# Projections of keys and values as whole 128x128 matmuls in place of four column tiles, in a cross-attention and expert kernel

## What was changed

Each unit of keys uses all 128 columns of the array in one matmul in place of four matmuls of 32 columns; so do the 16 extra columns of the third chunk. Each chunk of values does the same, but for the last chunk of a batch, which keeps four column tiles, because one of them takes other weights. The columns that are streamed, the PSUM bank, the semaphores and the order of the units stay.

```diff
@@ unit_k
-                for ct in range(4):
-                    r = slice(32 * ct, 32 * ct + 32)
-                    m = pe.matmul(key[r, 0:whole], sh.wk[:, 0, g, r], w[:, 0:whole], start=True, stop=True)
+                m = pe.matmul(key[:, 0:whole], sh.wk[:, 0, g, :], w[:, 0:whole], start=True, stop=True)
                 if c == 2:
-                    for ct in range(4):
-                        r = slice(32 * ct, 32 * ct + 32)
-                        m = pe.matmul(key[r, DOFF:DOFF + DCA], sh.wk[:, 1, g, r], w[:, DOFF:DOFF + DCA], start=True, stop=True)
+                    m = pe.matmul(key[:, DOFF:DOFF + DCA], sh.wk[:, 1, g, :], w[:, DOFF:DOFF + DCA], start=True, stop=True)
                 m.then_inc(key_full, 1)
@@ unit_v
                 for t in (2 * k, 2 * k + 1):
+                    if t < KT - 1:
+                        m = pe.matmul(key[:, (t % 2) * D:(t % 2 + 1) * D], yT[n.b % 3][:, t * 128:(t + 1) * 128], sh.wv[0][:], start=True, stop=True)
+                        continue
                     for ct in range(4):
                         dca = t == KT - 1 and ct == 3
                         m = pe.matmul(key[32 * ct:32 * ct + 32, (t % 2) * D:(t % 2 + 1) * D],
```

## The program it belongs to

```python
y_dca = y[:, -16:, :]; y_main = y[:, :-16, :]             # y: 32 x 1500 x 128
kv_dca = (y_dca @ Wkv_dca + bkv_dca).reshape(b, 16, 2, H, HD)
k_dca = _ln(kv_dca[:, :, 0], kn_dca_w, kn_dca_b); v_dca = kv_dca[:, :, 1]
q = _ln((x @ Wq + bq).reshape(b, 56, H, HD), qn_w, qn_b)
kv = concatenate([y_main @ Wk + bk, y_main @ Wv + bv], -1).reshape(b, 1484, H, 2 * HD)
k = _ln(kv[..., :HD], kn_w, kn_b); v = kv[..., HD:]
ctx = _attn(q, k, v) + _attn(q, k_dca, v_dca)
x = x + ctx @ Wo + bo                                      # then the expert layer
```

## Baseline

| what | value |
|---|---|
| median of 3 runs | 1441.77 us (1436.72 to 1444.98) |
| the profiled execution's own time, its span | 1443.68 us, 1441.9 us |
| mean granted TensorE clock | 0.967 of full speed |
| TensorE matmuls busy | 1378.0 us (96%) |
| VectorE, ScalarE, GpSimd busy | 848.5 us (59%), 721.9 us (50%), 513.0 us (36%) |
| from 120 to 1000 us of the span: TensorE busy | 877.98 of 880 us, granted clock 1.00 |
| there: VectorE, ScalarE, GpSimd busy | 596.46, 536.43, 394.25 us |
| `unit_k` matmuls (L429), whole span | 199.0 us busy, 1536 records |
| `unit_v` matmuls (L442), whole span | 202.6 us busy, 3008 records |

### Profiler output for the unedited kernel

One profiled execution on the slowest core, in us unless ns is written; L12 is line 12 of the kernel. 1 busy time (PEld: TensorE's weight loads), 2 busy tenths in 40 slices (PEclk: granted clock), 3 DMA queues, 4 the chain that ended last, 5 costly groups with the idle time before them and its releaser, 6 DMA issues. The chain is left out here.

```text
span 1441.9 us, 65483 instructions
## 1 busy us (share of the span) xinstructions
PE 1378.0 (96%) x29992; PEld 935.7 (65%) x29999; DVE 848.5 (59%) x1391; ACT 721.9 (50%) x1098; POOL 513.0 (36%) x682
## 2 busy tenths in 40 slices
PE   4899999999999999999999999999998999999969
PEld 2436766777666666667766666667666776456428
DVE  6567676666666776666676666776665324412431
ACT  2526666666666666665666666666564424100013
POOL 2334444444444444444444444444442112000000
PEclk9989999999999999999999999999999867999989
DMA  6133333333333333333333334333313048000341
GB/s 130 36 89 72 68 68 73 79 73 70 74 81 84 72 67 68 68 69 77 78 69 69 72 73 93 71 68 68 67 47 111 3 120 182 1 0 21 105 121 52
DMA packets 250386, 104.87 MB, mean 73 GB/s; under 512 B 210240, under 2 KB 241792, under 8 KB 250112
## 3 DMA queue, kind: packets, MB, share of 16 engines
q1 hardware_dynamic: 244730, 96.29, 29.9%
q10 hardware_dynamic: 5382, 4.40, 1.1%
HBM read 95.73 MB, written 4.91 MB: 70 GB/s over the span
## 5 line engine op out<-in xcount | busy, mean ns | idle before, releaser
L708 ACT ACTIVATE a_pt<-score 128x896 f32<-128x896 f32 x384 | 352.3, 918 | 256.1 <-PE score L485 131.0
L485 PE MATMUL score<-a_q_max,a_kT 32*128 32x112 f32 x6144 | 447.9, 284 | 2.1 <-ACT a_pt L708 1.4
L466 PE MATMUL wide<-a_kT,a_q_cur 32*112 32x512 f32 (+1 forms) x1536 | 419.4, 622 | 7.8 <-ACT a_pt L708 6.0
L912 DVE TENSOR_REDUCE a_m_part<-wide 112x2 f32<-112x1024 f32 x256 | 312.5, 1221 | 178.6 <-PE wide L466 174.3
L485 PEld LDWEIGHTS score<-a_q_max,a_kT 32*128 32x128 f32 x6144 | 379.1, 189 | 4.2 <-ACT a_pt L708 4.0
L787 POOL TENSOR_TENSOR a_sq<-kc 128x512 f32<-128x512 f32 x192 | 217.2, 1131 | 349.8 <-ACT kc L722 281.8
L540 PE MATMUL acc<-a_pt,a_v 128*32 128x56 f32 x12288 | 236.0, 218 | 2.3 <-issue 2.2
L466 PEld LDWEIGHTS wide<-a_kT,a_q_cur 32*112 32x112 f32 x1536 | 105.5, 170 | 181.1 <-issue 151.5
L914 DVE TENSOR_REDUCE a_m_part<-wide 112x2 f32<-112x920 f32 x128 | 142.6, 1114 | 124.4 <-PE wide L475 124.4
L540 PEld LDWEIGHTS acc<-a_pt,a_v 128*32 128x32 f32 x12288 | 177.4, 111 | 46.8 <-issue 4.4
L442 PE MATMUL key<-wv,a_yT 128*32 128x256 f32 x3008 | 202.6, 382 | 0.0
(11 more groups left out here) (243 smaller groups left out, 1668.7 us busy)
## 6 DMA issues: line engine op xcount, KB each, us to landing
a_r_wide<-a_r_rows SPq DMA_DIRECT2D x256, 175.8 KB
y<-in_ctx_dram SPq DMA_DIRECT2D x128, 184.0 KB
w_up<-in_Wg_dram SPq DMA_DIRECT2D x12, 352.0 KB
w_up<-in_Wu_dram SPq DMA_DIRECT2D x12, 352.0 KB
w_down<-in_Wd_dram SPq DMA_DIRECT2D x12, 352.0 KB
a_r_rows<-a_r SPq DMA_DIRECT2D x96, 23.2 KB, 1.7
y<-in_ctx_dram SPq DMA_DIRECT2D x128, 1.5 KB
y<-in_ctx_dram SPq DMA_DIRECT2D x128, 2.0 KB
```

The source lines that it names most:

```text
L466: m = pe.matmul(ps[0:PR, j % 2, 0:w], q_cur[n.par][r, g, :], kT[n.par][g][r, c * BANK:c * BANK + w], start=True, stop=True)
L485: m = pe.matmul(score[:, j % 2, k * PR:(k + 1) * PR], kT[it.par][g][r, t * 128:(t + 1) * 128], q_max[g][r, 0, :], start=True, stop=(t < KT ...
L708: act.activation(pt[e % 2][:].rearrange("p j k q -> p j (k q)"), score[:, :, 0:4 * PR], ACT.Exp).then_inc(probs_done, 1)
L912: ins = dve.tensor_reduce(m_part[g][0:PR, pairs, c], ps[0:PR], AX.X, ALU.max)
```

## Expected

The prediction took TensorE to bound the kernel where the change acts. Switches of tile shape added 46 and about 6 us, a cheaper way out returned 11, summing to +41 us: 1483 us, range 1455 to 1508.

## On the chip

The kernel now needs 5.8% more time.

The changed kernel takes 1524.12 us (median of 4 runs, 1515.13 to 1529.36) beside 1442.83 us for the kernel before (4 runs). The ratio is 1.0579, with a 95% interval of 1.0536 to 1.0621: 81.3 us slower. The profiled execution has a span of 1513.3 us at a mean granted clock of 0.973, where the one before had 1441.9 us at 0.967. The two spans are 71 us apart, less than the medians, as the clock was higher in the later one; span times clock puts them 78 us apart (an estimate).

The account below looks back on a forecast made before the run.

Parts of the forecast that it names:

- What bounds the kernel: From 120 to 1000 us TensorE is busy 877.98 of 880 us, so its own order's cost goes straight into the time.
- No gain inside a unit: Projection unit: four column tiles already run side by side, 0.86 us like a whole 128x128 matmul, so nothing to gain.
- An extra change of shape in each step: Between `pv` and the projection: one added switch to the whole array, 384 x 0.12 = 46 us.
- The rival: In the follow-up runs: whole float32 matmuls are dearer by wider weight loads, +47 us for values alone; no chance given.
- The time of a whole unit: Projection unit: 0.86 us of streaming, plus the switch of tile shape behind it, 0.12 to 0.14 us for column tiles.
- the way out of the whole array: Behind the projection unit: estimated 0.03 us cheaper than leaving column tiles, within bounds of 0 and 0.12; 11 us back.
- 64 further changes: Tiled half of the last value unit and variances behind another unit: 64 added switches, about 6 us.
- The strongest case for a faster kernel: 0.12 us is four tiles' staggered finish; about 350 units save 0.1 us each, about 1407 us; faster by over 0.5%: 0.07.

## Review

### Why the direction was right and the size half of what it is

The kernel took 81 us longer because TensorE, which has no idle time in the attention (880.00 of 880 us busy), now changes tile shape once more in each of nearly all 384 steps. That change is paid twice: the product of probabilities and values ahead of the projection unit takes 0.53 us in place of 0.42, and the unit itself takes 1.06 us in place of 0.98. The forecast counted the first cost and left out the second.

**What bounds the kernel: right.** The forecast had TensorE as the bound in the attention, so that its added time shows in full. With the change it is busy for 880.00 of 880 us from 120 to 1000 us of the span, at a granted clock of 1.00, and the time went from 1442.83 to 1524.12 us (ratio 1.0579, 1.0536 to 1.0621).

**No gain inside a unit: right.** The forecast said that four column tiles side by side stream a unit as fast as a whole matmul. Both hold TensorE for 0.86 us where the groups ahead and behind have their own shape. The Trainium skill puts it as a rule in TensorE: Matmul & The Clock Gate, section Part 3: Packing small matmuls: a pack spans one matmul plus about 4 ns for each further tile. By that figure three further tiles would add 12 ns (an estimate). The traces, read to 0.01 us, show 0.86 us for either form and nothing beyond that.

**An extra change of shape in each step: right, and the main cause.** Before, the product of probabilities and values and the projection shared the 32-column shape; now the array changes shape between them too. With the product of probabilities and values itself untouched, the distance from its start to the projection's grew from 0.42 to 0.53 us. The cause is shown in three ways. The same matmuls of the values, half whole and half tiled, cost +36 us with the tiled half next to the product of probabilities and values, and +52 us with the whole half there, which is one more change of shape in each unit. A whole matmul of only 16 columns ahead of each of the 384 tiled units cost +167 us, the same columns in four tiles +24 us. And among whole-array neighbours at the start of the program the whole unit took 0.86 us and the tiled one 1.00, so there the unit gains. The rival, that whole matmuls are dearer as such because of their weight loads, fails for units of 256 and 512 columns: the two orders have the same loads, a unit of values costs the 1.06 us of a unit of keys with twice its loads, and among whole-array neighbours the whole unit is the cheaper one. It holds in small for matmuls of 16 columns. There a whole one takes 0.14 us among whole-array neighbours and four tiles 0.04 to 0.06, so of the 167 us about 112 are the change of shape and back.

**The time of a whole unit: the step that failed.** The forecast took 0.12 us for the change of shape behind the product of probabilities and values, and held the way out of the whole array to be 0.03 us cheaper than that of column tiles. So the unit itself, with the change of shape behind it, would take 0.95 us. It takes 1.06, against 0.98 before: 0.08 dearer, not 0.03 cheaper. The missing term is the head of the unit, which the forecast put at nothing: a unit that is entered from column tiles and left for whole-array work takes 0.96 us, 0.10 over the 0.86 of a unit with whole-array work on both sides. Over 384 units that is 38 us. The way out was sized well: 0.10 us (1.06 less 0.96) against the 0.12 of column tiles. A second thing was put at nothing. The third chunk of keys has 16 more columns; as a whole matmul they make its unit grow by 0.17 us (0.93 before, 708.42 to 709.35; 1.10 after, 752.38 to 753.48) in place of 0.08, which is 6 us over 64 units.

So a change of shape costs on both sides: about 0.10 us behind the last matmul of the old shape, and up to 0.10 us more at the head of the new one. TensorE's weight loads show what differs, here around the start of the matmuls of the variances (column tiles that stand behind one unit of twelve), before the change (their first matmul starts at 714.55) and after it (at 759.18):

```profile
713.64 0.61 PEld L442 LDWEIGHTS key<-wv,a_yT 128*32 128x32 f32 x16
714.34 0.35 PEld L452 LDWEIGHTS wide<-a_sq,tab 128*32 128x32 f32 x8
```

```profile
758.12 0.73 PEld L437 LDWEIGHTS key<-wv,a_yT 128*128 128x128 f32 x4
759.18 0.16 PEld L451 LDWEIGHTS wide<-a_sq,tab 128*32 128x32 f32 x8 [0.33 <-issue]
```

Where the shape stays, the next weights are loaded from 714.34, 0.21 us ahead of the first matmul that uses them, while the old ones still run. Where it changes, the loader stands idle for 0.33 us and begins at 759.18, with the first matmul's own start, and in front of the unit it does the same (758.12). The Trainium skill says in TensorEngine Tiling (Array Packing), section Tiling Modes, that "Changing tiling mode (not just tile) drains the TensorE"; the trace agrees in that the group ahead of the change holds TensorE for 0.11 us longer, and adds that the head of the next shape is paid as well.

**Why the head was missed.** It was in the trace before the change, in small: four transpositions that followed a tiled unit took 0.49 us (35.17 to 35.66), and in the trace after, where they follow a whole unit, they take 0.44 (35.25 to 35.69). The forecast read the 1.00 us of the tiled unit as the price of the switch and did not ask whether the group behind it had grown too. These transpositions grew by 0.05 us, not by 0.10: the head is not the same for every group. For column tiles it is smaller still, 0.02 to 0.03 us (the variances' matmuls take 1.50 us behind a whole unit and 1.47 behind a tiled one), so the rows before the change could give its sign but not its size.

```profile
35.25 0.60 PE L579 MATMUL wide<-ident,a_v 128*128 128x128 f32 x4
35.69 1.02 PE L595 MATMUL wide<-a_v,a_q_mat 128*128 128x512 f32 x2
```

**The whole account.** Read from start to start in the steady part, the product of probabilities and values together with the unit grew by 0.19 us for eight of the twelve units of a batch, by 0.28 for the two with the third chunk of keys, by 0.31 for the unit ahead of the variances, and by 0.34 for the last unit of values, half whole and half tiled. That is 2.73 us a batch, 87 us for 32 batches. By kind:

| part | measured | forecast |
|---|---|---|
| the change of shape behind the product of probabilities and values, 0.11 us | 42 us | 46 us |
| the unit, 0.08 us dearer | 31 us | -11 us |
| 64 further changes (ahead of the variances, inside the last unit of values) | 9 us | 6 us |
| the 16 columns of the third chunk of keys as a whole matmul | 6 us | 0 |

The matmuls of the variances, behind a whole unit, add 1 us more. About 3.5 us don't arise: ten units of keys near the start stand mostly among whole-array neighbours, where nothing is lost (after six of them the first matmul of the variances begins at 51.43 us, at 51.41 before), and thirteen more have no such product ahead of them. That leaves about 85 us. The measured 81, with an interval of 77 to 90, fit. The unit came 42 us above its forecast, which is close to the whole miss of 41 (1524 against 1483) partly by chance, as the smaller differences nearly cancel. With the values alone changed the kernel took 46 us more.

**The strongest case for a faster kernel fell.** It held that the 0.12 us behind column tiles is their staggered finish, so that whole matmuls would leave without it. Whole matmuls pay 0.10 us too when another shape follows (1.06 us against 0.96), and the product of probabilities and values pays 0.11 us for the same tiles when the whole array follows them.

### What to carry to other kernels

Cost a change of tile shape by its neighbours: count how often TensorE's order changes shape before and after, and price each change on both sides, the longer group ahead of it and the longer head of the group behind it. Here a tile shape that seems too narrow for a 128-wide product was the fast one, because the matmuls next to it have that shape: column tiles side by side lose nothing in streaming. Read such a price from start to start, in two places of the trace where the same work has different neighbours.

### What the runs showed of the hardware beyond the forecast

- The first weight load behind a change of shape starts only with the first matmul of the new shape, and the cost of a unit rises with its tile's width. A unit takes 0.98 us with tiles of 32 columns, 1.02 with 64 and 1.06 with 128, and the mean weight load of these tiles takes 110, 137 and 189 ns:

```profile
L442 PEld LDWEIGHTS key<-wv,a_yT 128*32 128x32 f32 x3008 | 84.2, 110 | 37.5 <-issue 4.0
L442 PEld LDWEIGHTS key<-wv,a_yT 128*64 128x64 f32 x1408 | 84.5, 137 | 42.1 <-issue 3.8 <-ACT a_v L740 0.8
L437 PEld LDWEIGHTS key<-wv,a_yT 128*128 128x128 f32 x704 | 117.9, 189 | 25.2 <-ACT a_v L734 1.5
```

  The head is shorter than the load. The three means lie on a line of 83 ns plus 0.82 ns for each column (an estimate from these rows), and the share of the columns, 26, 53 and 106 ns, is close to the heads that were measured or follow from them: about 0.02, 0.04 and 0.10 us. That fits an exposed load; that it is the load and nothing else is argued, and no run isolates it. In TensorE: Matmul & The Clock Gate, section Part 2, the Trainium skill says that the time of a weight load scales with its columns, and these means agree in direction.
- A whole matmul of 16 columns ahead of a tiled unit, behind column tiles, costs 0.44 us: 167 us over 384 of them. Among whole-array neighbours such a matmul takes 0.14 us. As four column tiles next to column tiles the same 16 columns cost 0.06 us.
- For the group that is left, it is the change that counts and not the distance between the shapes: the product of probabilities and values, in tiles of 32 columns, goes from 0.42 to 0.53 us whether tiles of 64 columns or the whole array follow.
